# The last eight pairs as a group of six and a final group of two with its own code path

**Trace summary.** The page is one execution under the profiler, slowest core; times in us unless marked ns, Lnnn a source line. Parts: engine busy times, 40 slices in busy tenths (PEclk is TensorE's granted clock), DMA queues, the critical chain, the costliest instruction groups (busy, mean ns, idle before and its releaser), DMA issues.

```text
span 462.2 us, 11303 instructions; the slowest of 8 cores (458.0 to 462.2 us)
## 1 busy us (share of the span) xinstructions
PE 391.0 (85%) x4556; PEld 291.9 (63%) x4556; DVE 135.4 (29%) x391; ACT 122.7 (27%) x445; POOL 29.0 (6%) x84
## 2 busy tenths in 40 slices
PE   0999989889976898998668889996889899979875
PEld 0999876565644566776445667764556577656674
DVE  4000110123220348520001477300014592101494
ACT  1021021116220256121002473211113732111561
POOL 0000000001000001100010020000100200100030
PEclk9999999989997999999879999999789999999858
DMA  7999999999999999999999999999999999992000
GB/s 198 346 296 359 327 341 324 346 330 344 330 334 336 336 329 341 337 334 335 331 339 337 338 324 336 338 332 335 341 328 341 344 329 337 332 330 82 1 1 9
DMA packets 23229, 138.72 MB, mean 300 GB/s; under 512 B 2805, under 2 KB 3530, under 8 KB 14602
## 3 DMA queue, kind: packets, MB, share of 16 engines
q1 hardware_dynamic: 22224, 137.09, 88.8%
q10 hardware_dynamic: 954, 0.89, 0.7%
HBM read 137.58 MB, written 0.40 MB: 299 GB/s over the span
## 4 chain that ended last, share of the span: by engine, by line
PE 42%; DMA 42%; DVE 6%; ACT 3%; issue 3%; POOL 2%; SPq 1%; ACTq 0%; POOLq 0%
DMA ring<-in_wkq 40%; PE ps_w L449 15%; PE ps_kq L449 11%; PE ps_o L449 8%; PE ps_v L449 3%; DMA ring<-in_w3t 2%; PE ps_mix L449 2%; DVE work L1112 2%; PE ps_att L449 2%; ACT d_stack L887 1%; PE ps_att L579 1%; SPq L434 1%; DVE work L1104 1%; DVE work L1122 1%; POOL d_part L1207 1%
## 5 line engine op out<-in xcount | busy, mean ns | idle before, releaser
L449 PE MATMUL ps_kq<-ring,xring 128*8 128x96 f32 (+1 forms) x2328 | 126.0, 294 | 36.4 <-DMA ring<-in_wkq 36.1
L449 PEld LDWEIGHTS ps_kq<-ring,xring 128*8 128x8 f32 (+1 forms) x2328 | 93.5, 112 | 56.2 <-issue 48.7
L449 PE MATMUL ps_v<-ring,xring 128*64 128x192 f32 x744 | 81.6, 341 | 1.1 <-DMA ring<-in_wv 1.1
L1017 DVE TENSOR_TENSOR kT_sb<-ps_att,p 96x256 f32<-96x256 f32 x32 | 13.5, 421 | 171.3 <-PE ps_att L579 171.3
L449 PEld LDWEIGHTS ps_v<-ring,xring 128*64 128x64 f32 x744 | 45.5, 137 | 22.7 <-issue 16.0
L449 PE MATMUL ps_o<-wout,work 128*128 128x192 f32 (+1 forms) x240 | 43.0, 345 | 0.9 <-DVE work L1122 0.5
L896 ACT ACTIVATE work<-ps_w,neglam 128x128 f32<-128x128 f32 (+1 forms) x120 | 32.4, 349 | 23.7 <-DVE work L1104 23.4
L449 PEld LDWEIGHTS ps_o<-wout,work 128*128 128x128 f32 (+1 forms) x240 | 33.9, 178 | 3.6 <-DVE work L1122 1.9
L1112 DVE TENSOR_TENSOR_SCAN work<-work 128x544 f32<-128x544 f32 (+5 forms) x35 | 33.4, 955 | 1.1 <-ACT work L896 1.0
L825 ACT ACTIVATE probT<-ps_att 128x16 f32<-128x16 f32 x32 | 5.9, 183 | 100.2 <-PE ps_att L449 100.1
L814 ACT ACTIVATE prob<-ps_att,smax 40x64 f32<-40x64 f32 x32 | 9.9, 309 | 80.7 <-DVE smax L1028 80.5
(11 more groups left out here) (160 smaller groups left out, 349.1 us busy)
## 6 DMA issues: line engine op xcount, KB each, us to landing
ring<-in_wkq SPq DMA_DIRECT2D x64, 1152.0 KB, 28.1
ring<-in_wv SPq DMA_DIRECT2D x63, 576.0 KB, 27.2
xring<-in_x SPq DMA_DIRECT2D x16, 768.0 KB, 28.8
ring<-in_w3t SPq DMA_DIRECT2D x3, 768.0 KB, 12.0
work<-in_w2t SPq DMA_DIRECT2D x1, 2304.0 KB, 20.3
wout<-in_w1t SPq DMA_DIRECT2D x1, 2304.0 KB, 27.2
wout<-in_wout SPq DMA_DIRECT2D x1, 2304.0 KB, 24.9
ring<-in_w SPq DMA_DIRECT2D x1, 576.0 KB, 6.4
```

Of the source, the lines that this page charges most:

```text
L449: return nc.tensor.matmul(o, l, r, start=start, stop=stop, skip_group_check=True)
L1017: v.tensor_tensor(kT_sb[:, :, :, :].rearrange("p h e c -> p (h e) c"), ps_att[0:DH, 0:256].rearrange("p (i c) -> p i c", c=NB), bk[:, n, : ...
```

**Old kernel.**

| | us |
|---|---|
| time, median of 3 (lowest to highest) | 465.66 (465.17 to 467.37) |
| span of the profiled execution, slowest core (all cores 458.0 to 462.2) | 462.2 |
| TensorE matmul busy | 391.0 (85%) |
| VectorE busy | 135.4 (29%) |
| ScalarE busy | 122.7 (27%) |
| chain that ended last | PE 42%, DMA 42%, DVE 6%, ACT 3% |

**Task.**

```
q, k, v = flat @ Wq + bq, flat @ Wk + bk, flat @ Wv + bv      # per patch n
attn = softmax(q k^T / sqrt(192) over the batch) @ v
att  = layernorm(attn) * ln_g + ln_b + flat @ p1_w + p1_b
h    = (((att @ w0 + b0) @ w1 + b1) ... @ w4 + b4);  proj = h + att @ p2_w + p2_b
h    = concat(cls_tok, softmax(proj))                          # 65 tokens x 192
x    = layernorm(h); delta = softplus(x @ Wd + bd); B, C = x @ WB, x @ WC
state[t] = exp(-delta * lam) * state[t-1] + delta * B          # 192 x 16 states, over the tokens
h    = h + (state * C) @ Wout + bout
x8   = clip(round(layernorm(h) / 0.02), -128, 127)
out  = h + (x8 @ weight_t) * 0.0002 + bias
```

**Change tried.** The group list becomes 8, 8, 8 and 6 pairs, and pairs 30 and 31 form a final group FINAL of 4 tokens x 8 images = 32 rows. The group of six has 96 rows, and its 24 tiles go in five batches. The loop of the schedule ends ahead of pair 30. One hand-written list, closing_steps, holds the products of pairs 30 and 31, the group of six and the final group (steps f_...). The values of pair 29 are loaded ahead of the weights of pair 30. The final group keeps its data in the ring slot that pair 29 leaves free, replicates the step size by an f32 selection matrix without splitting it into bf16 parts, takes all 24 tiles in two batches, and sums its outputs in four row blocks of ps_mix that are then joined. The unread products are gone. The output of the group of six is cut into chunks of two tiles.

```diff
-GROUP_PAIRS = (8, 8, 8, 8)
+GROUP_PAIRS = (8, 8, 8, 6)
+FINAL_PAIRS = 2
...
-        starts = [0, 3, 7, 11, 15, 19, 22, NT]
+        starts = [0, 5, 10, 15, 20, NT] if self.M == 96 else [0, 3, 7, 11, 15, 19, 22, NT]
...
+FT, FM = FINAL.T, FINAL.M
+F_STAT = (FINAL.g, FINAL.g + 1, FINAL.g + 1)
+FTILES = NT // 2
+FBATCHES = ((0, FTILES // 2), (FTILES // 2, FTILES))
+assert FM == QUAD
+CHUNK = 2
...
-def last_steps(g):
-
-    names = ("center unread1 attn_turn unread1 project unread5 soften step_bias token_turn unread1 step_size "
-             "softplus0 copy_bc0 spread0 stack0 softplus1 stack_rest0 split0 decay0 spread1 copy_bc1 decay1 "
-             "split1 scan0 spread2 stack1 read0 decay2 stack_rest1 spread3 output0 scan1 decay3 scan2 spread4 "
-             "spread5 output1 read1 output2 decay4 spread6 output3 scan3 read2 read3 decay5 scan4 output4 "
-             "decay6 read4 scan5 output5 read5 scan6 output6 unread4 read6 quantise quant_turn ffn finish "
-             "store")
-    parts = [(name.rstrip("0123456789"), name) for name in names.split()]
-    return [(step, int(name[len(step):] or 0), g) for step, name in parts]
+def closing_steps():
+
+    names = ("place29 v29.0 v29.1 v29.2 copy_v29 mix28 mix29 "
+             "center kq30.0 attn_turn kq30.1 project kq30.2 copy_kq30 soften step_bias turn30 token_turn score30 "
+             "step_size softplus0 copy_bc0 f_open f_own kq31.0 spread0 stack0 softplus1 f_copy_own stack_rest0 split0 "
+             "decay0 kq31.1 copy_kq31 spread1 copy_bc1 place30 decay1 split1 turn31 scan0 spread2 stack1 score31 read0 "
+             "decay2 stack_rest1 v30.0 v30.1 v30.2 copy_v30 scan1 spread3 place31 out0 out1 decay3 read1 scan2 spread4 "
+             "v31.0 out2 v31.1 out3 v31.2 copy_v31 decay4 read2 mix30 mix31 "
+             "f_step_bias f_center scan3 out4 f_attn_turn out5 f_project read3 f_logits out6 f_soften scan4 out7 f_normalise "
+             "out8 read4 out9 f_token_turn f_resid out10 f_step_size f_softplus out11 quantise f_delta f_spread0 f_spread1 "
+             "f_join_bias f_input0 quant_turn f_input1 f_scan0 f_read0 f_output0 f_scan1 ffn f_read1 f_output1 finish store "
+             "f_part f_join f_quantise f_quant_turn f_ffn f_finish f_store")
...
-    for n in range(final):
+    for n in range(FINAL.p0):
...
-    last = ends[final]
-    order.append(("kq", 0, final))
-    hook()
-    order.append(("place", 0, final - 1))
-    order.append(("kq", 1, final))
-    order.append(("copy_kq", 0, final))
-    order.append(("mix", 0, final - 2))
-    hook()
-    order.append(("v", 0, final - 1))
-    order.append(("turn", 0, final))
-    hook()
-    order.append(("v", 1, final - 1))
-    order.append(("score", 0, final))
-    hook()
-    order.append(("v", 2, final - 1))
-    order.append(("copy_v", 0, final - 1))
-    order.append(("v", 0, final))
-    order.append(("place", 0, final))
-    order.append(("v", 1, final))
-    order.append(("v", 2, final))
-    order.append(("copy_v", 0, final))
-    order.append(("mix", 0, final - 1))
-    order.append(("mix", 0, final))
     for steps in waiting:
         order += steps
-    order += last_steps(last)
-    return order
+    return order + closing_steps()
...
+        F_STEP, F_TURN, F_ROWS = ps_kq, ps_att, ps_v
+        F_REP = (ps_att, ps_v)
...
+                if n == FINAL.p0:
+                    load_values(n - 1)
...
-                if n not in (0, RING):
+                if n not in (0, RING, FINAL.p0):
...
-            def unread_products(count):
-                for _ in range(count):
-                    mm(ps_kq[:, 0:D], ident[:, :], bout_bc[:, :], True, True)
...
+            def output_chunk(g, c):
+
+                if c == 0:
+                    pe.wait_ge(delta_ready, 2 * g.g + 2)
+                    pe.wait_ge(resid_ready, g.g + 1)
+                    mm(ps_o[0:g.M, 0:D], by_row[g.T][:, :], resid[0:g.M, :], True, False)
+                for j in range(c * CHUNK, (c + 1) * CHUNK):
+                    batch = [j0 <= j < j1 for j0, j1 in g.batches].index(True)
+                    last = mm(ps_o[0:g.M, 0:D], y_buf[:, j * g.M:(j + 1) * g.M], wout[:, j, :], False, j == NT - 1)
+                    if j == c * CHUNK or j == g.batches[batch][0]:
+                        last.wait_op(y_ready, g.b0 + batch + 1, "sem-ge")
+                    if j + 1 == g.batches[batch][1]:
+                        last.then_inc(y_used, 1)
+
+            def f_open():
+                pe.wait_ge(s_eps_ready, FINAL.g - 1)
+                pe.wait_ge(own_copied, FINAL.g - 1)
+                mm(ps_mix[0:FM, OWN_COLS], quads[:, 0:FM], crow[:, :], True, False)
+
+            def f_turn(src, source_ready, count, at, ready):
+                for h in range(2):
+                    last = nc.tensor.transpose(F_TURN[0:DH, at + h * FM:at + (h + 1) * FM], src[:, h * DH:(h + 1) * DH],
+                                               ident[0:FM, 0:FM])
+                    if h == 0:
+                        last.wait_op(source_ready, count, "sem-ge")
+                last.then_inc(ready, 1)
+
+            def f_project():
+                pe.wait_ge(v_copied, FINAL.p0 + 1)
+                for h in range(2):
+                    last = mm(F_ROWS[0:FM, 0:D], f_attnT[:, h * FM:(h + 1) * FM], gw[:, h, :], h == 0, h == 1)
+                    if h == 0:
+                        last.wait_op(attnT_ready, FINAL.g, "sem-ge")
+                last.then_inc(proj_ps, 1)
+
+            def f_step_bias():
+                pe.wait_ge(v_copied, NPAIR)
+                for h in range(2):
+                    mm(F_STEP[0:DH, h * FM:(h + 1) * FM], rows1[:, h * DH:(h + 1) * DH], ones1[:, 0:FM], h == 0, False)
+
+            def f_step_size():
+                for h in range(2):
+                    for k in range(2):
+                        last = mm(F_STEP[0:DH, h * FM:(h + 1) * FM], wd[:, k, h * DH:(h + 1) * DH],
+                                  f_xsT[:, k * FM:(k + 1) * FM], False, k == 1)
+                        if h == k == 0:
+                            last.wait_op(xsT_ready, FINAL.g + 1, "sem-ge")
+                last.then_inc(f_wd_ps, 1)
+                for h in range(2):
+                    for k in range(2):
+                        last = mm(F_ROWS[:, h * FM:(h + 1) * FM], wbc[:, k, h, :, :].rearrange("p c n -> p (c n)"),
+                                  f_xsT[:, k * FM:(k + 1) * FM], h == k == 0, k == 1)
+                last.then_inc(f_bc_ps, 1)
+
+            def f_spread(i):
+                if i == 0:
+                    pe.wait_ge(f_tables_ready, 3)
+                    pe.wait_ge(f_delta_ready, 1)
+                else:
+                    pe.wait_ge(f_bc_ready, 1)
+                t0, t1 = FBATCHES[i]
+                for t in range(t0, t1):
+                    last = mm(F_REP[i][:, (t - t0) * 2 * FM:(t - t0 + 1) * 2 * FM], f_sel[:, t * 128:(t + 1) * 128],
+                              f_delta, True, True)
+                last.then_inc(f_rep_ps, 1)
+
+            def f_join_bias():
+                pe.wait_ge(resid_ready, FINAL.g + 1)
+                mm(F_STEP[0:FM, 0:D], by_row[FT][:, :], f_resid, True, False)
+
+            def f_output(i):
+                for t in range(*FBATCHES[i]):
+                    for h in range(2):
+                        at = 2 * t + h
+                        r = QUAD * (at % 4)
+                        last = mm(ps_mix[r:r + FM, 0:D], f_y[:, at * FM:(at + 1) * FM], wout[:, h * FTILES + t, :], at < 4,
+                                  at >= NT - 4)
+                        if at == 2 * FBATCHES[i][0]:
+                            last.wait_op(f_y_ready, i + 1, "sem-ge")
+                last.then_inc(f_out_ps, 1)
+
+            def f_join():
+                mm(F_STEP[0:FM, 0:D], join[0][:, :], f_part, False, True).wait_op(f_part_sum, 1, "sem-ge").then_inc(f_joined, 1)
+
+            def f_quant_turn():
+                for h in range(2):
+                    last = mm(F_TURN[0:DH, h * FM:(h + 1) * FM], q8[0:FM, h * DH:(h + 1) * DH], identb[0:FM, 0:FM], True, True)
+                    if h == 0:
+                        last.wait_op(q8_ready, FINAL.g + 1, "sem-ge")
+                last.then_inc(q8T_ps, 1)
+
+            def f_ffn():
+                for h in range(2):
+                    last = mm(F_ROWS[0:FM, 0:D], q8T[:, h, 0:FM], w8[:, h, :], h == 0, h == 1)
+                    if h == 0:
+                        last.wait_op(q8T_ready, FINAL.g + 1, "sem-ge")
+                last.then_inc(ffn_ps, 1)

...
+            def f_scan_input(i):
+
+                t0, t1 = FBATCHES[i]
+                count = 2 * (t1 - t0)
+                rep = F_REP[i][:, 0:count * FM]
+                drop = f_neglam[:, 2 * t0:2 * t1].unsqueeze(2).to_broadcast([128, count, FM])
+                b = f_bc[:, 0:FM].unsqueeze(1).to_broadcast([128, count, FM])
+                if i == 0:
+                    dve.wait_ge(f_tables_ready, 3)
+                    dve.wait_ge(f_bc_ready, 1)
```

(168 more changed lines are left out.)

121 lines of the change are left out of this document (112 added, 9 removed).

**Effect.** Slower: a run takes 4.0% more time than it did.

| | before | after |
|---|---|---|
| time, median (lowest to highest), us | 466.19 (465.17 to 467.37) | 484.66 (484.38 to 485.36) |
| ratio after / before, 95% interval | | 1.040 (1.038 to 1.042) |
| span of the profiled execution, slowest core, us | 462.2 | 483.2 |
| span of core 7 in it, us | 462.2 | 480.5 |
| matmul records of TensorE | 4556 | 4656 |

The account below looks back on a forecast made before the run. TensorE, nearly full around the last two pairs, was taken as the bound: last mix at 438.5 plus 28.5 us behind it gives a 467 us span against 462.2, so about 470 us instead of 465.66; range 462.5 to 475 us.

Parts of the forecast that it names:

- The last group's work moved ahead of the last mix does not fit into the waits.: TensorE, ahead of the last mix: some 15 us of the six-pair group's work put there, against 3.3 us of waits.
- About 2 us of waits for the softmax and layer-norm steps.: TensorE, ahead of the last mix: about 2 us of waiting for these steps, on top of some 15 us of work.
- The last mix at about 438.5 us.: End of the last mix on TensorE: at about 438.5 us instead of 426.8.
- the 2 us of slow clock: TensorE before the last mix: some 2 us of slow clock, counted with 3.3 us of waits as room for added work.
- 28.5 us behind the last mix.: Last mix to end: 12.5 us to step size, 7 replicating, scan and read, 2 outputs and joining, 7 quantising, products, store.
- VectorE has the quantising of the group of six ahead of the final step size.: VectorE, behind the last mix: this order helps keep the tail from getting short; 12.5 us put to the step size.
- More waits are filled than counted, the last mix comes by 431 us and the kernel is faster: Rival, ahead of the last mix: same 28.5 us behind it, time about 463 us; faster by over 0.5% had chance 0.25.

**Why the kernel is slower, and where the prediction missed.**

The main cause: the change puts the group of six's work on TensorE ahead of the last mix, where TensorE had almost no time to spare (3.3 us of waits between 402 and 418 us in the kernel before), and the chain behind that mix shrinks by only 2.3 us. On core 7 the last mix ends at 447.3 us instead of 426.7, 20.6 us later; from there to the end it is 33.2 us instead of 35.5; the span grows by 18.3 us. This is read from the timelines. Moving the scans, the replicating products and the outputs of the group of six behind the last mix shortened the stretch ahead of it from 38.3 to 29.5 us, but the whole gained only 4.2 us. About 7 of the 18.5 us are TensorE's clock: with the changed kernel's waits filled by products that nobody reads, the ratio to before fell from 1.040 to 1.024, 7.3 us, though TensorE had more to do. The other 11 us stay when the clock is mostly held.

Point by point:

- "The last group's work moved ahead of the last mix does not fit into the waits." Right, and it decided the sign. The moved work was put at 15 us. With the waits filled it takes about 14.5 us in the trace, counted from the start of each of its rows to the start of the next.
- "About 2 us of waits for the softmax and layer-norm steps." Wrong, 6.3 us: 0.70 for the weights, 1.48 for the normalised rows, 0.58 and 0.39 in the scores, and 3.14 us for the second half of the step size, which GpSimd splits. About 1.35 of these 3.14 us come from one subtraction on GpSimd: it took 1.71 us beside a scan on VectorE, and 0.36 us with the scans moved behind the last mix. TensorE takes its steps in program order, so the longest wait also held back the values of pairs 30 and 31: it ends at 434.4, and the weights had landed, as the DMA share from 430 to 440 us is 0.01.
- "The last mix at about 438.5 us." Wrong, 447.3 on core 7: 4.3 us by those waits and about 3 us by the clock (38.3 us from pair 30's first product to the last mix, 35.2 with the waits filled; in these the final group's own product took 4.05 and 3.22 us, the values of pair 30 3.85 and 2.17). The remaining 1.4 us are about two smaller terms. Pair 30's first product starts 6.2 us later, of which only 5.4 are work that changed places. And the 2 us of slow clock that the sum set against the moved work were 1.4 us in the trace before, 36 records in 3.24 us that take 1.81 at full clock.
- "28.5 us behind the last mix." The parts were right at a held clock and too short in the changed kernel. With the waits filled they measured 28.2 us (12.4, 7.6, 2.3 and 5.9 us); in the changed kernel, 33.2 us. The step size came 13.0 us behind the mix (12.5 forecast). Replicating, scan and read took 10.1 us (7 forecast), outputs and joining 4.1 us (2 forecast), at a granted clock of 0.50 from 460 to 470 us and 0.66 from 470 us to the end: the two batches of replicating products took 2.79 and 2.77 us, and 1.52 and 1.50 with the waits filled; the two output batches 2.15 us each, and 1.18 us each with the waits filled. The last part took 6 us (7 forecast).
- "VectorE has the quantising of the group of six ahead of the final step size." Right: with the step size put first the stretch behind the last mix was 30.2 us instead of 33.2.
- "More waits are filled than counted, the last mix comes by 431 us and the kernel is faster" did not happen. Even with scans and outputs of the group of six moved behind the last mix, the whole was at a ratio of 1.031: the mix came 8.8 us sooner after pair 30's first product, and the stretch behind it was 40.5 us instead of 33.2.

The forecast had the way of the change right, and two terms of its sum too small: the waits ahead of the last mix, put at 2 us and measured at 6.3, and the clock. It counted the moved work and the 28.5 us behind the last mix at full clock, and even took 2 us off for slow clock that the moved work would fill. The stretch ahead of the last mix came out 8.8 us longer than forecast and the one behind it 4.7 us, 480.5 us of span on core 7 instead of 467. The profile before had warned: in its last group the granted clock was 0.75 and 0.57 in the windows from 430 and from 440 us (core 7, busy us by engine, granted clock, DMA share, GB/s):

```profile
430.00:440.00 10.00, 7.03 (x36) 5.23 (x34) 4.99 (x17) 6.64 (x25) 0.74 (x3) 0.75 0.00 1
440.00:450.00 10.00, 8.57 (x40) 7.80 (x41) 9.62 (x13) 6.46 (x24) 3.23 (x5) 0.57 0.01 2
```

Ahead of the slow stretches of the changed kernel stand waits: TensorE idled 1.48 and 0.58 us before 418, and soon after the own product of the final group took 4.05 us for 12 matmul records that took 2.11 us on a core with the full clock; it idled 3.14 us before 434, and the 24 records of pair 30's values took 3.85 us instead of 2.17. The Trainium skill, "TensorE: Matmul & The Clock Gate", in the section "What's actually happening", puts it so that "the default state is throttled, and activity releases the throttle". By that rule filling the waits should give speed back, and the runs agree, with 7.3 us.

A cause that was weighed and fell: that the change lost the products which the old chain ran only to keep TensorE active. Taken out of the kernel before, they cost 1.4 us (ratio 1.003, interval 1.000 to 1.006).

How the other 11 us divide between the order of the steps and work that is now done twice is not settled. With five sixths of the final group's own product and two thirds of its output tiles left out, the kernel gained 3.0 us, less than the 5 to 6 us that had been counted for the removed products, as the slow clock moved on to the 36 records of pair 31's keys and queries (3.19 us instead of 1.81). With order and filling both changed the ratio was 1.023 (1.014 to 1.032). The core that kept most of its clock there ended at 468.6 us, 5 to 9 us above its own times in the kernel before on the same chip. That is one core of one execution, and no run took the repeated work away at a held clock.

**What to carry to other kernels.**

Before splitting the last group off to shorten a tail, add up what an engine with one program order has to do between the last transfer and the end: a wait in interleaved latency steps holds back everything behind it, also the products whose data lie ready. Rows are not the price of a group: the own product took 2.11 us for 32 rows and 2.22 for 128 at full clock, and the first step of the layer-norm chain 0.41 and 0.42 us; only the output tiles of 32 rows, placed side by side in the array's columns, were cheaper. And count TensorE products behind a stretch of waits at half clock, at first, and check the clock of the windows that already look like the stretch to come.

**What the runs showed of the hardware.**

- Fewer columns pay only when successive products go to different column blocks. With the waits filled, 24 records of 32 columns, placed in turn in four row blocks of the result, took 1.18 us, 0.05 us each; 16 of 96 columns took 2.84 us, 0.18 us each. But 12 records of 32 columns that all went to one block took 2.11 us on a core with a granted clock of 1.00 from 410 to 430 us (core 3, order and filling both changed), against 2.19 us for 12 of 96 columns and 2.22 for 12 of 128:

```profile
420.25 2.11 PE L478 MATMUL ps_mix<-pf,xown 128*32 128x192 f32 x12
```

  The Trainium skill, "TensorEngine Tiling (Array Packing)", section "Theoretical Speedup", gives up to four times for 32 or fewer; the first case agrees, 0.05 us a record against 0.18.
- GpSimd slows down beside VectorE. The subtraction in the split of the step size (96x96) took 1.71 us while VectorE moved the keys and ran a scan. With the scans moved behind the last mix VectorE had nothing to do at that time, and the same subtraction took 0.36 us. Timeline of core 7, in the changed kernel and then with the scans moved:

```profile
431.28 1.71 POOL L1528 TENSOR_TENSOR delta<-delta,d_part 96x96 f32<-96x96 f32 x1
...
431.61 1.23 DVE L1328 TENSOR_TENSOR_SCAN work<-work 128x520 f32<-128x520 f32 x1
```

```profile
420.01 0.36 POOL L1527 TENSOR_TENSOR delta<-delta,d_part 96x96 f32<-96x96 f32 x1
```

  Which of VectorE's two operations did it, the move of the keys or the scan, was not tried by itself.
- One kernel's cores can differ by 6.8 us, mostly by the clock: from 450 to 460 us the granted clock was 0.89 on one core and 0.50 on another, with 87 and 42 matmul records. The slower one had also waited 1.72 us for weights where the other waited 0.94.
